# Half-row gate and up products of two shared units, placed between the query tiles of the last attention batch

## The edit

The first two units of group 0 are computed in halves of 256 rows, at tiles n = 25, 27, 29 and 31: two products of 256 columns each into bank 5, a Silu of 256 columns, a product of 256 columns. The high and low parts of group 0's rows are made at n = 22 and 23 instead of 30 and 31. The results of these units lie in xT[0] instead of prob[0]. The units that follow move two places ahead in TensorE's order, and some steps on ScalarE and VectorE with them.

```diff
-        hs = [[... for a in (prob, pT)[n] for h in range(2)] for n in range(2)]
+        hs = [[... for a in ((xT[0], prob[0]), pT)[n] for h in range(2)] for n in range(2)]
+        AHEAD = 2
+        HALF_AT = [NA - 7, NA - 5, NA - 3, NA - 1]
+        def half_at(n):
+            return HALF_AT.index(n) if n in HALF_AT else -1
+        def half_rows(a, j):
+            return a[:, j % 2 * 256:j % 2 * 256 + 256]
...
 # scalar
+            def half_silu(j):
+                after(act, "hgu", 2 * j)
+                act.activation(half_rows(sil[j // 2], j), bank(5, 256), ACT.Silu).then_inc(S["hsilu"], 1)
...    (at the end of each tile)
-                if n >= NA - 2:
-                    x2_high(n - NA + 2)
+                if half_at(n) >= 0:
+                    half_silu(half_at(n))
+                if n == NA - TB - 2:
+                    x2_high(0)
+                if n == NA - 1:
+                    x2_high(1)
...
             pT_out(NA - 1)
-            silu(0, 0)
-            silu(0, 1)
+            silu(0, 2)
             weights(NG - 2)
-            silu(0, 2)
             silu(0, 3)
+            silu(1, 0)
             row_copy(NG - 1)
             t2_out(NG - 1)
-            silu(1, 0)
             silu(1, 1)
...
 # vector
+            def half_mul(j):
+                after(ve, "hsilu", j)
+                after(ve, "hgu", 2 * j + 1)
+                ve.tensor_tensor(half_rows(hs[0][j // 2], j), half_rows(sil[j // 2], j), bank(5, 256, 256),
+                                 ALU.mult).then_inc(S["hmul"], 1)
...    (at the end of each tile)
-                if n == NA - 1:
+                if half_at(n) >= 0:
+                    half_mul(half_at(n))
+                if n == NA - TB - 1:
                     x2_rest(0)
...
             add_attn(NA - 2)
+            mul(0, 2)
             top_two(NG - 2)
-            mul(0, 0)
             add_attn(NA - 1)
             aggr_2(NG - 1)
-            mul(0, 1)
+            x2_rest(1)
+            mul(0, 3)
             positions(NG - 2)
             norm_2(NG - 1)
-            mul(0, 2)
-            x2_rest(1)
-            mul(0, 3)
             mul(1, 0)
+            mul(1, 1)
             top_two(NG - 1)
+            x2_rest(2)
             add_shared(0)
-            mul(1, 1)
-            x2_rest(2)
             mul(1, 2)
...
 # tensor
+            def half_up(j):
+                after(pe, "fo", 6 * B - 1)
+                after(pe, "wlo", NSH - 1)
+                after(pe, "x2lo", 0)
+                after(pe, "hmul", j - 1)
+                for m in range(2):
+                    product(bank(5, 256, 256 * m), part(0, 2 * m + j // 2, 0), part(0, 2 * m + j // 2, 1), half_rows(x2h[0], j),
+                            half_rows(x2l[0], j)).then_inc(S["hgu"], 1)
...    (in the loop over tiles, behind score(n) and the fills)
+                if half_at(n) >= 0:
+                    half_up(half_at(n))
                 p_transpose(n - 1)
                 pv(n - 2)
...
-            logits(NG - 2)
             p_transpose(NA - 1)
             after(pe, "wlo", NX - 1)
-            up(0, 0)
+            up(0, 2)
+            logits(NG - 2)
             pv(NA - 2)
-            up(0, 1)
+            up(0, 3)
             pv(NA - 1)
             ranks(NG - 2)
             pe.wait_ge(s_w, 16)
-            up(0, 2)
             down(0)
-            up(0, 3)
+            up(1, 0)
             down(1)
+            up(1, 1)
             t2(NG - 1)
-            up(1, 0)
             down(2)
+            up(1, 2)
             logits(NG - 1)
-            up(1, 1)
             down(3)
-            up(1, 2)
+            up(1, 3)
             down(4)
             ranks(NG - 1)
-            up(1, 3)
             down(5)
```

More of the change, by code:

```diff
@@ L143, in build @@
         sil = [sb(f"sil{n}", [P, 512]) for n in range(2)]
-        hs = [[a[:, h * 512:h * 512 + 512] for a in (prob, pT)[n] for h in range(2)] for n in range(2)]
+        hs = [[a[:, h * 512:h * 512 + 512] for a in ((xT[0], prob[0]), pT)[n] for h in range(2)] for n in range(2)]
         x2h = [sb(f"x2h{n}", [P, 512], F32R) for n in range(2)]
@@ L267, in build @@
             "st2 pow2 norm2 t2 t2o row1 lg rt1 gap tanh rk rt2 "
-            "gu silu mul dn addb "
+            "hgu hsilu hmul gu silu mul dn addb "
             "padpos tabr tab tx xhi emeta wslot eh esilu emul ey eyout yid yall fin").split()}
@@ L512, in _ @@
                     weight_high(n - 1)
-                if n >= NA - 2:
-                    x2_high(n - NA + 2)
+                if half_at(n) >= 0:
[4 more added lines that the diff above has]
+                    x2_high(1)
             def silu(g, u):
                 n = 4 * g + u
-                after(act, "gu", 2 * n)
+                if n in (AHEAD, AHEAD + 1):
+                    after(act, "hmul", 2 * (n - AHEAD) + 1)
+                after(act, "gu", 2 * (n - AHEAD))
                 act.activation(sil[n % 2][:], bank(unit_banks(n)[0]), ACT.Silu).then_inc(S["silu"], 1)
             pT_out(NA - 1)
-            silu(0, 0)
-            silu(0, 1)
+            silu(0, 2)
             weights(NG - 2)
-            silu(0, 2)
             silu(0, 3)
+            silu(1, 0)
             row_copy(NG - 1)
             t2_out(NG - 1)
-            silu(1, 0)
             silu(1, 1)
@@ L761, in mul @@
                 n = 4 * g + u
-                after(ve, "silu", n)
-                after(ve, "gu", 2 * n + 1)
+                after(ve, "silu", n - AHEAD)
+                after(ve, "gu", 2 * (n - AHEAD) + 1)
                 ve.tensor_tensor(hs[g % 2][u], sil[n % 2][:], bank(unit_banks(n)[1]), ALU.mult).then_inc(S["mul"], 1)
@@ L1114, in up @@
                 n = 4 * g + u
-                after(pe, "mul", n - 2)
+                after(pe, "mul", n - 2 - AHEAD)
+                if n == AHEAD:
+                    after(pe, "prob", NA - 1)
+                if n == AHEAD + 1:
+                    after(pe, "hmul", 2 * AHEAD - 1)
                 after(pe, "x2lo", g)
@@ L1123, in down @@
                 g, u = n // 4, n % 4
-                after(pe, "mul", n)
+                if n < AHEAD:
+                    after(pe, "hmul", 2 * n + 1)
+                else:
+                    after(pe, "mul", n - AHEAD)
                 parts = 2 if g == NG - 1 else 1
```

## The program it belongs to

```python
x = x + attn(layernorm(x), Wk, Wq, Wv)      # 4 batches x 1024 tokens x 128, causal, one head
x = x + ffn(layernorm(x), ...)

def ffn(x, ...):                            # 4096 tokens, C = 128, HID = 256
    shared = sum(_ffn(xf, sw1[i], sw2[i], sw3[i]) for i in range(2))
    rw, sel = top_k(xf @ router_w.T + expert_bias, 2)
    rw = softmax(rw)
    out = sum over 8 experts of combine weight * _ffn(xf, w1[e], w2[e], w3[e])
    return out + shared

def _ffn(x, w1, w2, w3):
    return silu(x @ w1.T) * (x @ w3.T) @ w2.T
```

## Baseline

| | |
|---|---|
| time, median of 3 | 309.3 us |
| profiled execution, its time / span | 309.38 / 307.3 us |
| TensorE busy | 292.9 us (95%) |
| VectorE / ScalarE / GpSimd busy | 207.7 / 175.9 / 155.1 us |
| granted TensorE clock | full in all 40 slices |
| share of the chain that ended last | PE 87%, DVE 6%, ACT 3% |
| ScalarE busy, slices 13 to 18 (of 7.7 us, from 99.9 us on) | 4, 5, 3, 8, 4, 3 tenths |

### One profiled run, no edit

One profiled execution on the slowest core, in us unless ns is written; L12 is line 12 of the kernel. 1 busy time (PEld: TensorE's weight loads), 2 busy tenths in 40 slices (PEclk: granted clock), 3 DMA queues, 4 the chain that ended last, 5 costly groups with the idle time before them and its releaser, 6 DMA issues.

```text
span 307.3 us, 7307 instructions
## 1 busy us (share of the span) xinstructions
PE 292.9 (95%) x2144; PEld 256.1 (83%) x2145; DVE 207.7 (68%) x786; ACT 175.9 (57%) x331; POOL 155.1 (50%) x180
## 2 busy tenths in 40 slices
PE   1999989999999999899999999999999999999996
PEld 1567767778878777788888999999999999988885
DVE  4566789866756778485897666666666665447876
ACT  2597578647865453843333877777777777533330
POOL 6200305647665575747650077777777777740000
PEclk9999999999999999999999999999999999999999
DMA  7913125101110111101232133333333331009942
GB/s 198 336 48 98 35 70 173 55 1 52 38 52 27 46 36 35 47 27 52 97 131 71 52 96 104 98 109 103 102 101 100 103 84 53 21 16 294 303 142 70
DMA packets 31962, 28.25 MB, mean 92 GB/s; under 512 B 3864, under 2 KB 28577, under 8 KB 31937
## 3 DMA queue, kind: packets, MB, share of 16 engines
q1 hardware_dynamic: 27520, 19.47, 22.8%
q0 software_dynamic: 4416, 8.47, 8.5%
HBM read 15.37 MB, written 13.20 MB: 93 GB/s over the span
## 4 chain that ended last, share of the span: by engine, by line
PE 87%; DVE 6%; ACT 3%; DMA 1%; POOL 1%; issue 1%; SPq 0%; DVEq 0%
PE ps L982 11%; PE ps L1196 11%; PE ps L984 11%; PE ps L983 11%; PE ps L1131 9%; PE ps L1046 9%; PE ps L1019 7%; PE ps L1033 5%; PE ps L1001 3%; PE ps L1174 3%; PE ps L1067 3%; ACT prob L445 2%; PE ps L1005 2%; DMA smalls<-small 1%; PE ps L997 1%; DVE nmax L633 1%
## 5 line engine op out<-in xcount | busy, mean ns | idle before, releaser
L408 POOL DMA_INDIRECT ybuf<-yrow,yid x74 | 73.2, 989 | 40.5 <-DVE yrow L910 21.2
L387 POOL DMA_INDIRECT xbuf<-xrow,pos x64 | 63.1, 985 | 21.0 <-issue 18.0
L898 DVE TENSOR_TENSOR ehid<-esil,ps 128x512 f32<-128x512 f32 (+1 forms) x39 | 25.8, 661 | 33.8 <-ACT esil L556 33.7
L982 PE MATMUL ps<-gT_hi,w_slot 128*128 128x256 f32 (+1 forms) x156 | 46.9, 301 | 0.1
L519 ACT ACTIVATE sil<-ps 128x512 f32<-128x512 f32 x32 | 19.2, 599 | 46.3 <-PE ps L984 44.5
L984 PE MATMUL ps<-gT_hi,w_slot 128*128 128x256 f32 (+1 forms) x156 | 43.8, 281 | 0.0
L983 PE MATMUL ps<-gT_lo,w_slot 128*128 128x256 f32 (+1 forms) x156 | 43.8, 281 | 0.0
L568 ACT ACTIVATE w_slot<-w_parts 128x1024 fp32r x39 | 41.0, 1052 | 0.4 <-issue 0.4
L1196 PE MATMUL ps<-w_dn,ehid 128*128 x296 | 39.7, 276 | 0.2 <-issue 0.2
L1046 PE MATMUL ps<-v_sb,pT 128*128 128x129 f32 x288 | 37.9, 277 | 0.6 <-DVE x_all L644 0.4
L556 ACT ACTIVATE esil<-ps 128x512 f32<-128x512 f32 (+1 forms) x39 | 22.4, 575 | 27.8 <-PE ps L984 27.8
(11 more groups left out here) (157 smaller groups left out, 576.9 us busy)
## 6 DMA issues: line engine op xcount, KB each, us to landing
xg<-xbuf SPq DMA_DIRECT2D x35, 130.0 KB
raw<-wall SPq DMA_DIRECT2D x10, 256.0 KB, 2.7
xrow<-ybuf SPq DMA_DIRECT2D x8, 256.0 KB, 5.5
xbuf<-padrow SPq DMA_DIRECT2D x15, 130.0 KB, 3.3
out<-x_all SPq DMA_DIRECT2D x7, 256.0 KB, 2.8
x_all<-x SPq DMA_DIRECT2D x3, 512.0 KB, 7.0
w_dn<-wall SPq DMA_DIRECT2D x1, 1280.0 KB, 8.6
ybuf<-yrow,yid POOLq DMA_INDIRECT x74, 2.3
```

What stands on the lines that cost most here:

```text
L387: pl.indirect_dma_start(out=xbuf, out_offset=bass.IndirectOffsetOnAxis(ap=pos[:, g, n:n + 1], axis=0), in_=xrow[k][b % 2][:, tile, :], in_ ...
L408: pl.indirect_dma_start(out=ybuf, out_offset=bass.IndirectOffsetOnAxis(ap=yid[q][:, k:k + 1], axis=0), in_=yrow[q][:, k, :], in_offset=Non ...
L982: pe.matmul(dst, a_lo, b_hi, start=True, stop=False)
```

## On the chip

New time over old: 1.0027, so close to no change.

The changed kernel takes 310.44 us (median of 12 runs, 309.29 to 311.11) against 309.6 us before (12 runs, 309.08 to 310.01): ratio 1.0027, 95% interval 1.0015 to 1.0038. The profiled execution took 310.61 us, its span is 308.6 us.

What follows compares the result with a forecast made beforehand. TensorE, busy nearly without a break, was taken to set the end; about 2 us of new waits would eat 1.6 us of removable waits and 0.3 us of issue gap, about +0.2 us: 309.5 us, range 307.7 to 311.8.

Steps and rivals of the forecast that it cites:

- the waits of TensorE that the change can fill: Last batch: TensorE waits 0.46 us for an exponential, 0.49 and 0.69 for copies; some 1.6 us could go.
- an issue gap of 0.3 us: TensorE, near those waits: 0.3 us of issue gap, counted with the 1.6 us as what new waits eat.
- The products only moved: TensorE: 24 half steps (2.9 us) replace 12 whole ones (2.8 us).
- six more table loads between the exponentials: ScalarE, Silu between exponentials: seven table loads in place of one, 7.7 us more in about 24 us.
- a wait at the ranks of about 0.6 us: TensorE at the ranks: a new wait of 0.6 us, part of about 2 us of new waits.
- one of up to 1 us for the low part of the second group's rows: TensorE, low part of the second group's rows: a new wait of up to 1 us, within the about 2 us.
- a sum of +0.2 us: Whole kernel: new waits of about 2 us eat the 1.6 us and 0.3 us; about +0.2 us, no change.
- The loads' own term: TensorE among the tiles: new waits of about 0.3 us at each of two or three value products.
- The exponentials behind them: ScalarE: the exponential and the copies of the next even tile start 1 to 1.5 us later.
- The rival: Loads delay even tiles' exponentials; TensorE waits about 0.8 us more at each of three tiles: 311.7 us; chance of slower 0.36.

## Afterwards

### Why the prediction was right, and where its reason was not

**The verdict held, with some luck.** The prediction said no change, 309.5 us, with a range of 307.7 to 311.8; measured were 310.44 us and a ratio of 1.0027, just within the 0.3% that it called the same. Its chances were nearly even (faster 0.30, same 0.34, slower 0.36), so it hardly ruled anything out, and the measured interval, 1.0015 to 1.0038, says that the kernel did get a little slower. Of the 0.94 us between forecast and measurement, 0.3 lie in the time before: the forecast started from 309.3 us, and more runs gave 309.6.

**What could be gained was right.** It summed the waits of TensorE that the change can fill to 1.6 us and an issue gap of 0.3 us; they were 0.46, 0.49, 0.69 and 0.29 us. With the half units in place and both costs below taken away, the stretch from tile n = 24 to the routed experts took 66.61 us in place of 68.53, which is 1.92 us less.

**The products only moved, as said.** 24 half steps replace 12 whole ones, each about half as long. The first step of a unit takes longer than the others (0.20 us in place of 0.12 for a half, 0.32 in place of 0.23 for a whole), and that is paid four times in place of two, some 0.15 us in all; the sum of the stages doesn't show it apart.

**The main cause of the outcome is the order of VectorE behind the loop; ScalarE is the smaller part.** The prediction said that the price lies on ScalarE, in six more table loads between the exponentials. It did foresee a wait at the ranks of about 0.6 us (0.52 measured) and one of up to 1 us for the low part of the second group's rows (0.74 measured), but counted them with the rest of that price. With Silu replaced by tanh in the half units, which needs no load, these two waits stayed to the hundredth and the kernel took 309.29 us. With all loads kept and only two steps moved on VectorE (the low part first, the top two ahead of a product), both waits went and the kernel took 308.32 us. By stages, the loads cost 0.89 us among the tiles, VectorE's order 1.79 us behind them; with both taken away, the kernel took 307.29 us. The account closes: the stretch took 68.53 us before, 69.27 with the change, and 66.61 without the two costs, so 1.92 us were gained and 2.66 given back. That is 0.74 us slower, against 0.84 in the medians.

**The sum was too small, although its terms were close.** The waits that the prediction lists add up to 2.2 to 2.5 us (two or three of 0.3, then 0.6, then up to 1), but it entered about 2 against a gain of 1.9. Measured were 0.89 us by the loads, 0.59 at the ranks, 0.98 at the low part, and some 0.2 us in two units around 160 us, again behind products of VectorE, which the prediction did not have. That is why a sum of +0.2 us became +0.74. The delays of 0.59 and 0.98 us are larger than the idle times of 0.52 and 0.74 us: the work behind starts before the matmuls ahead have ended where it need not wait (by 0.24 us at the down product), and behind a wait that overlap is lost as well.

**The loads' own term held.** Waits of 0.3 us at two or three tiles, 0.6 to 0.9 us in all, were expected, and the loads cost 0.89. The exponentials behind them came 0.5, 2.2 and 0.9 us later than without loads, where 1 to 1.5 was forecast. The waits came at the transposes rather than at the value products: one of 0.33 us is new, and one of 0.24 is what the loads left of an old one of 0.49, which went entirely without them. The rival, in which the loads alone push the time to 311.7 us, is what they do without products to cover them: four Silu added to the kernel before, at the same tiles, gave 312.26 us. The Trainium skill says, in ScalarE: Activation LUTs, Table sets, that activations are to be batched by table set. These runs agree in direction, but six loads of 1.28 us cost 0.89 us on TensorE's path, since other work lay beside them.

### What to carry to other kernels

When work moves from behind a stage into its gaps, look at what follows it in the old place: everything behind is wanted sooner by the time that was taken out, and the helpers' order there must be set anew. Here two moved lines on VectorE, with no work added or taken away, turned a ratio of 1.0027 into 0.9963. A function that needs another table can be put between others if the engine on the path has work of its own for that time: here 7.7 us of loads cost 0.89 us. That cost is read by taking the loads away, not by adding up their durations.

### What was not expected of the hardware

A wait of TensorE cost more than its idle time shows: 0.74 us of idle put the next unit back by 0.98 us, and one of 0.52 us put the ranks back by 0.59. And four kernels that are the same up to tile n = 24 (the changed one and three variants of it) reach the transposes of rows ahead of that tile at 99.15 to 100.27 us in their profiles, a spread of 1.1 us that is larger than the change's effect. It is there ahead of 40 us already (38.35 to 39.48 us at the first transposes of rows); its cause is not known. Effects of this size have to be read between two marks inside a trace.
